# Four engine queues of a fused attention and butterfly block in a new order, with VectorE's small mixes placed elsewhere

**Profile.** The page is one execution under the profiler, slowest core; times in us unless marked ns, Lnnn a source line. Parts: engine busy times, 40 slices in busy tenths (PEclk is TensorE's granted clock), DMA queues, the critical chain, the costliest instruction groups (busy, mean ns, idle before and its releaser), DMA issues.

```text
span 144.1 us, 2517 instructions
## 1 busy us (share of the span) xinstructions
PE 130.4 (91%) x756; PEld 101.1 (70%) x756; DVE 102.1 (71%) x343; ACT 97.2 (67%) x194; POOL 98.0 (68%) x143
## 2 busy tenths in 40 slices
PE   3989989998659399997999999999999999999991
PEld 3659868895555178986759769649697387847880
DVE  4879699589999998889899797886919476100101
ACT  4056985979927534969598797779585988564130
POOL 7785775489928733999899889998896978200000
PEclk9999999999999956999999999999999999999999
DMA  4777002250000000000000100100022000120011
GB/s 141 242 276 190 14 11 80 65 162 2 0 5 0 0 0 2 0 0 5 0 0 0 73 5 0 73 2 0 2 74 76 0 0 0 73 77 0 18 55 73
DMA packets 7324, 6.46 MB, mean 45 GB/s; under 512 B 2654, under 2 KB 4876, under 8 KB 7312
## 3 DMA queue, kind: packets, MB, share of 16 engines
q1 hardware_dynamic: 7160, 6.18, 13.3%
q10 hardware_dynamic: 152, 0.13, 0.3%
HBM read 4.21 MB, written 2.11 MB: 44 GB/s over the span
## 4 chain that ended last, share of the span: by engine, by line
PE 73%; DVE 15%; ACT 6%; issue 3%; DMA 1%; DVEq 0%; ACTq 0%
PE bank L1325 21%; PE bank L1307 19%; PE bank L1187 7%; PE bank L1287 3%; DVE f L1059 3%; PE bank L1295 3%; PE bank L1231 2%; PE bank L1252 2%; DVE wmod_s L1043 2%; DVE qk L897 2%; PE bank L1199 2%; PE bank L1335 2%; PE bank L1321 2%; ACT e L644 1%; PE bank L1176 1%
## 5 line engine op out<-in xcount | busy, mean ns | idle before, releaser
L1325 PEld LDWEIGHTS bank<-w_down_g,act 128*128 128x128 f32 x256 | 30.3, 192 | 4.2 <-issue 4.0
L1325 PE MATMUL bank<-w_down_g,act 128*128 128x128 f32 x256 | 32.2, 278 | 0.0
L694 ACT ACTIVATE act<-bank,b_up 128x512 f32<-128x512 f32 x32 | 21.3, 686 | 13.6 <-PE bank L1307 13.4
L1307 PE MATMUL bank<-h3T,w_up 128*128 128x512 f32 x64 | 29.5, 593 | 0.0
L968 DVE TENSOR_TENSOR x<-bank,x 128x512 f32<-128x512 f32 x8 | 5.5, 689 | 22.3 <-PE bank L1325 22.3
L1307 PEld LDWEIGHTS bank<-h3T,w_up 128*128 128x128 f32 x64 | 11.2, 191 | 9.6 <-issue 9.1
L1187 PE MATMUL bank<-wp,hT 128*128 128x256 f32 x48 | 14.0, 431 | 2.8 <-DVE qk L897 2.8
L638 ACT ACTIVATE e<-bank,one 128x512 f32<-128x512 f32 x16 | 10.6, 683 | 7.1 <-PE bank L1187 7.1
L663 ACT ACTIVATE nh<-hs,nb,rs 128x128 f32<-128x128 f32 x32 | 13.2, 484 | 1.0 <-POOL nb L458 0.9
L415 POOL TENSOR_TENSOR n<-n,rep 128x512 f32<-128x512 f32 x8 | 10.2, 1272 | 5.3 <-PE bank L1199 5.3
L675 ACT ACTIVATE n<-x,nb,rs 128x128 f32<-128x128 f32 x32 | 13.0, 481 | 0.8 <-POOL nb L466 0.7
(11 more groups left out here) (155 smaller groups left out, 268.2 us busy)
## 6 DMA issues: line engine op xcount, KB each, us to landing
x<-L_attn_input_tensor_dram SPq DMA_DIRECT2D x8, 256.0 KB, 4.7
out_dram<-x SPq DMA_DIRECT2D x8, 256.0 KB, 2.0
rep<-rows_dram SPq DMA_DIRECT2D x4, 192.0 KB, 3.4
wmod_s<-in_L_wmod_dram SPq DMA_DIRECT2D x1, 256.0 KB, 3.0
q<-in_L_ffn_W_exp_dram SPq DMA_DIRECT2D x1, 256.0 KB, 3.1
wcon_s<-in_L_ffn_W_con_dram SPq DMA_DIRECT2D x1, 256.0 KB, 2.8
wmod_s<-in_L_wmod_dram ACTq DMA_DIRECT2D x1, 128.0 KB, 2.7
q<-in_L_attn_Wq_dram SPq DMA_DIRECT2D x1, 64.0 KB, 2.5
```

What stands on the lines that cost most here:

```text
L694: sc_e.activation(act[:, g % 2, c, :], bank[2 + u % 3][:, :], ACT.Gelu, bias=b_up[:, c:c + 1]).then_inc(gelu_done, 1)
L1307: pe.matmul(bank[2 + u % 3][:, :], w_up[:, c, :], h3T[:, g % 2, :], start=True, stop=True).then_inc(up_mm, 1)
L1325: ins = pe.matmul(to[:, t * P:(t + 1) * P], act[:, g % 2, c, t * P:(t + 1) * P], w_down_g[:, g // 2, c, :], start=False, stop=(c == CH - 1 ...
```

**Old kernel.**

| what | value |
|---|---|
| time, median of 3 runs | 146.71 us (145.63 to 148.31) |
| profiled execution | 145.96 us, its span 144.1 us |
| TensorE, matmuls | busy 130.4 us (91%) |
| VectorE | busy 102.1 us (71%) |
| ScalarE | busy 97.2 us (67%) |
| GpSimd | busy 98.0 us (68%) |
| load of Wd | issued at 7.31 us, 5.8 us to landing |
| load of W_exp, then b_exp | issued at 10.41 and 10.89 us, 3.1 and 3.5 us to landing |
| loads of up_weights, eight pieces | issued from 11.36 to 16.42 us |
| first query and key product on TensorE | starts at 13.80 us |

**Reference program.**

```python
mod = (silu(c) @ wmod).reshape(4, 6, 1, -1)          # sa, ca, ga, sb, cb, gb; ga, gb kept off zero
h = layernorm(x) * (1 + ca) + sa
q, k, v = elu(h @ Wq.T + bq) + 1, elu(h @ Wk.T + bk) + 1, h @ Wv.T + bv      # 16 heads of 8
kv = einsum('nshd,nshm->nhmd', k, v)
z = 1 / einsum('nlhd,nhd->nlh', q, k.sum(axis=1) + 1e-6)
hs = einsum('nlhd,nhmd,nlh->nlhm', q, kv, z).reshape(b, s, h) @ Wd.T + bd + h
x = x + ga * (layernorm(hs) * gamma + beta)
h = layernorm(x) * (1 + cb) + sb
h = gelu(butterfly(h @ W_exp + b_exp, up_weights, 512) + up_bias)   # 9 stages of 2x2 mixes
x = x + gb * (butterfly(h, down_weights, 512) @ W_con + b_con + down_bias)
```

**Change tried.** It puts the calls in all four engine queues in another order, and the two lists of bank uses with them. No instruction is added or taken out. VectorE's four mixes now stand between `save_ca()` and `save_kv(0)` (the fourth later), and `stats1(4)` ahead of them. On GpSimd `scale1(4)`, an rsqrt by power, comes ahead of `scale_r(0)`. On TensorE the transposes of Wd and W_exp come ahead of the rows of ca and the first query and key product, and the further steps are interleaved anew.

```diff
-TRANSPOSES = ("n0 n1 n2 r n3 w n4 n5 q0 q1 d n6 n7 q2 b q3 f0 f1 q4 q5 f2 f3 q6 q7 f4 f5 f6 f7").split()
+TRANSPOSES = ("n0 w n1 n2 n3 r n4 n5 q0 q1 n6 d n7 b q2 q3 f0 q4 f1 q5 f2 q6 f3 q7 f4 f5 f6 f7").split()
-PRODUCTS = ("i0 i1 i2 wd i3 k0 m0 a0 a1 k1 q0 m1 a2 k2 wu a3 m2 k3 m3 a4 a5 a6 a7").split()
+PRODUCTS = ("i0 wd i1 i2 i3 k0 m0 a0 a1 k1 q0 m1 wu a2 k2 a3 m2 k3 a4 m3 a5 a6 a7").split()
...
             columns()
             attention_diagonal()
+            scale1(4)
             scale_r(0)
             scale_r(1)
             divisor(0)
             divisor(1)
-            scale1(4)
             scale_r(2)
...
             gates()
+            stats1(4)
             save_ca()
+            mix0a()
+            phi(0)
             save_wp(2)
-            phi(0)
-            stats1(4)
+            product_low(0)
+            mix0b()
             phi(1)
-            product_low(0)
             save_wp(3)
+            mix1a()
+            product_low(1)
+            save_kv(0)
             phi(2)
-            save_kv(0)
-            product_low(1)
             divisors(0)
             divide(0)
             divisors(1)
             divide(1)
-            mix0a()
             phi(3)
             attention_out(0)
             product_top(1, r_dn)
             stats2(0)
             attention_out(1)
-            mix0b()
+            mix1b()
             save_kv(1)
-            mix1a()
             phi(4)
+            product_top(0, r_up)
+            divisors(2)
             stats2(1)
-            divisors(2)
-            mix1b()
+            divisors(3)
+            divide(2)
+            up_bias_sum()
+            divide(3)
             phi(5)
...
             c_transpose()
+            modulation1()
             warm(0)
-            warm(1)
-            modulation1()
-            biases()
             w_transposes()
             input_weights(0)
+            warm(1)
+            modulation2()
+            biases()
+            warm(2)
+            transposes1(0)
+            wd_transpose()
+            input_weights(1)
+            first_transposes()
             ca_rows()
-            transposes1(0)
+            qk_product(0, 0)
             transposes1(1)
-            input_weights(1)
-            warm(2)
-            qk_product(0, 0)
             qk_product(0, 1)
...
```

More of the change, by code:

```diff
@@ L542, in mixed0 @@
                 pool.tensor_tensor(w_down[:, :, :], q1[:, :, :], q2[:, :, :], ALU.add).then_inc(wdown_ready, 1)
+            bias_one()
             silu_copies()
-            bias_one()
             input_scale(1)
-            input_scale(2)
             scale1(0)
-            input_scale(3)
             scale1(1)
@@ L552, in _ @@
             scale1(3)
+            input_scale(2)
+            input_scale(3)
             columns()
             attention_diagonal()
+            scale1(4)
             scale_r(0)
@@ L563, in _ @@
             add_beta(2)
+            scale2(0)
             scale_r(3)
-            scale2(0)
             divisor(2)
@@ L568, in _ @@
             gated(0)
+            mix1(0, q1)
             scale2(1)
-            mix1(0, q1)
             mix1(1, q2)
             mixed1()
+            scale3(0)
             mix0(0, q1)
             mix0(1, q2)
-            scale3(0)
+            divisor(4)
             gated(1)
             mixed0()
-            scale_r(4)
+            scale2(2)
             gate_w_down(0)
             scale3(1)
-            divisor(4)
+            gated(2)
+            scale2(3)
             divisor(5)
-            scale2(2)
+            scale_r(4)
+            scale3(2)
             add_beta(3)
-            scale2(3)
-            gated(2)
+            divisor(6)
+            divisor(7)
             gated(3)
-            divisor(6)
-            scale3(2)
+            scale2(4)
+            scale_r(5)
+            gate_w_down(1)
             scale3(3)
-            scale_r(5)
             add_beta(4)
-            divisor(7)
-            scale_r(6)
[L595 to L601, removed]
+            gated(4)
+            scale2(5)
+            add_beta(5)
+            gated(5)
+            scale3(4)
+            scale_r(6)
             scale3(5)
@@ L604, in _ @@
             add_beta(6)
-            add_beta(7)
             scale2(6)
             gate_w_down(2)
+            gated(6)
             scale2(7)
-            gated(6)
+            scale3(6)
             gated(7)
-            scale3(6)
+            add_beta(7)
             scale3(7)
@@ L744, in _ @@
             tanh_c()
-            save_biases()
             save_wT()
             norm1(0, 2)
+            save_biases()
             norm1(1, 2)
+            save_wdT()
             save_n1T(0)
+            norm1(2, 0)
+            save_first()
+            norm1(3, 0)
             save_n1T(1)
-            norm1(2, 0)
             clamp(0, 0)
@@ L754, in _ @@
             exps(0)
-            norm1(3, 0)
             save_n1T(2)
             clamp(1, 0)
+            norm1(4, 0)
             clamp(1, 1)
             exps(1)
+            norm1(5, 0)
+            save_n1T(3)
             clamp(2, 0)
-            save_wdT()
+            clamp(2, 1)
             save_rows()
-            clamp(2, 1)
+            save_g(0)
             exps(2)
[L765 to L769, removed]
+            save_n1T(4)
+            norm1(6, 0)
+            save_n1T(5)
             clamp(3, 0)
             clamp(3, 1)
-            save_n1T(4)
             exps(3)
-            save_n1T(5)
             save_m(0)
             save_qT(0)
-            norm1(6, 0)
             save_qT(1)
+            clamp(4, 0)
+            clamp(4, 1)
             norm1(7, 0)
-            clamp(4, 0)
             save_g(1)
-            clamp(4, 1)
             exps(4)
+            save_n1T(6)
             save_rT()
+            clamp(5, 0)
             norm2(0)
-            save_n1T(6)
-            clamp(5, 0)
+            save_q0()
             clamp(5, 1)
+            save_n1T(7)
+            save_up_bias()
+            save_m(1)
             exps(5)
-            save_q0()
-            save_n1T(7)
+            clamp(6, 0)
+            save_qT(2)
             norm2(1)
-            save_m(1)
-            clamp(6, 0)
+            save_w_up()
             clamp(6, 1)
-            save_qT(2)
             exps(6)
             save_g(2)
+            save_qT(3)
             clamp(7, 0)
+            norm3(0)
             clamp(7, 1)
-            save_up_bias()
             exps(7)
             gelu_table()
-            norm3(0)
-            save_qT(3)
-            save_w_up()
             save_h3T(0)
+            save_g(3)
             gelu(0, 0)
             gelu(0, 1)
-            norm3(1)
+            save_m(2)
+            norm2(2)
             gelu(0, 2)
             gelu(0, 3)
-            save_g(3)
+            norm3(1)
+            save_qT(4)
             save_h3T(1)
-            save_m(2)
-            norm2(2)
             norm2(3)
-            save_qT(4)
-            save_m(3)
             gelu(1, 0)
@@ L822, in _ @@
             gelu(1, 2)
+            norm3(2)
             gelu(1, 3)
             save_qT(5)
-            norm3(2)
-            norm3(3)
             save_h3T(2)
-            save_h3T(3)
+            save_m(3)
             gelu(2, 0)
@@ L832, in _ @@
             norm2(4)
+            norm3(3)
+            gelu(2, 3)
+            save_qT(6)
+            save_h3T(3)
             norm2(5)
-            save_qT(6)
-            save_qT(7)
-            gelu(2, 3)
             gelu(3, 0)
             gelu(3, 1)
+            save_qT(7)
+            norm3(4)
             gelu(3, 2)
-            norm3(4)
             gelu(3, 3)
@@ L843, in _ @@
             save_h3T(4)
-            save_h3T(5)
             gelu(4, 0)
+            norm2(6)
             gelu(4, 1)
             gelu(4, 2)
-            norm2(6)
+            save_h3T(5)
+            gelu(4, 3)
             norm2(7)
-            gelu(4, 3)
             gelu(5, 0)
             gelu(5, 1)
+            norm3(6)
             gelu(5, 2)
             gelu(5, 3)
-            norm3(6)
+            save_h3T(6)
             norm3(7)
-            save_h3T(6)
             gelu(6, 0)
@@ L1109, in _ @@
             attention_out(1)
-            mix0b()
+            mix1b()
             save_kv(1)
-            mix1a()
             phi(4)
+            product_top(0, r_up)
+            divisors(2)
             stats2(1)
-            divisors(2)
-            mix1b()
+            divisors(3)
+            divide(2)
+            up_bias_sum()
+            divide(3)
             phi(5)
-            divide(2)
-            product_top(0, r_up)
             residual(0)
+            attention_out(2)
             phi(6)
-            divisors(3)
-            attention_out(2)
-            divide(3)
             save_kv(2)
+            attention_out(3)
             phi(7)
+            stats2(2)
+            divisors(4)
             residual(1)
-            up_bias_sum()
-            attention_out(3)
-            stats2(2)
```

(143 more changed lines are left out.)

**After the run.** The kernel now needs 3.9% less time.

The changed kernel takes 140.41 us (median of 4 runs, 140.26 to 140.66); the kernel before, run beside it, took 146.39 us. The ratio is 0.9609, with a 95% interval from 0.9562 to 0.9657. The profiled execution took 140.26 us, its span is 138.3 us. (Ratios leave disturbed runs out, so a median over all runs can lie a little above what its ratio gives.)

A forecast was written before the change was run, and what follows sets the result against it. The prediction took TensorE to bound the kernel from 71 us on, with VectorE holding it up before that. From 146.7 us it took 8.1 us off and added 2.0 us: 140.6 us, between 137.5 and 144.0 us.

The forecast's parts named there:

- The multiplies: VectorE's two groups of four multiplies, moved to 18 to 26 us, take 2 to 3 us in place of 7.9.
- The idle times and the clock: TensorE's two waits for phi (2.64 + 2.58 us) and 2.9 us lost to the clock go: 8.1 us off.
- The start: TensorE's start: 1 to 2 us idle for transposes of Wd and W_exp; with small waits, 2 us cost.
- The sum: Whole kernel: 146.7 - 8.1 + 2.0 = 140.6 us.
- The way to the other side: Moved multiplies wait for up_weights or meet GpSimd's 512-column products, TensorE idles 5 us, nothing is won: 147.5 us.

**Why the prediction was right, and which step was off.**

The prediction was 140.6 us, the median is 140.41 us. The main cause of the gain is the one it named: VectorE's two groups of four small multiplies, which phi (elu + 1) and so TensorE wait behind, no longer run beside GpSimd's 512-column products. They take 1.77 us in place of 7.91 us, and TensorE's idle time from 36 to 52 us fell from 5.48 us to nothing.

- **The multiplies.** It expected 2 to 3 us for both in place of 7.9 us; they took 0.86 + 0.91 = 1.77 us, the second group at 30 us and so later than the stretch of 18 to 26 us that was forecast. That it was the neighbours and not the order of everything else is shown from both sides. With the new order kept and the mixes alone put back, the groups took 2.91 and 4.77 us and the gain was gone (ratio 0.998 to the kernel before). With the old order kept but for GpSimd's long products, kept from beside the multiplies (three were put later, and the second group one step earlier), the groups took 0.86 and 0.88 us in their old stretch, and the ratio was 0.969, against 0.961 for the whole change. With the mixes (and what they need) alone moved to their new stretch it was 0.965. A held multiply took about 1.30 us in place of 0.27, one GpSimd product 1.27 us: it behaves as if it waited for a whole product. The Trainium skill, page "SBUF — State Buffer", section "Who interferes with whom", says that VectorE and GpSimd share a port pair that one instruction holds to its end, and counts this kind of multiply (`tensor_scalar`) among those that can need it. These rows agree with that. The rule makes no exception for the GpSimd instruction behind the rsqrt, and there the trace differs: four like multiplies took 1.10 us beside an rsqrt of 1.66 us, 0.28 us each, without a wait, so the measurement decides.
- **The idle times and the clock.** It took TensorE's two waits for phi, 2.64 + 2.58 us, and 2.9 us of speed lost to the clock behind them off the path, 8.1 us. TensorE's idle time from 36 to 52 us went from 5.48 us to nothing, and the granted clock from 52 to 62 us from 0.76 to 1.00; in all four runs of the changed kernel its mean was 0.998 or more. This term held. In the kernel before, the clock fell to 0.50 at 49.88 us, within the second wait, and stayed there to 56.71 us. Among the profiled executions it fell behind the start in those with the two long idle times (the kernel before, and the one with the mixes put back), and not in those where they were gone. But three runs with the mixes alone moved had a mean of 0.976 and were not profiled, so whether the idle time alone makes it fall stays open.
- **The start, the mis-sized term.** It allowed 2 us for the start and small waits, and counted the start's 1 to 2 us as a wait for the loads of Wd and W_exp. The size of the idle time was near (3.44 to 4.96 us in the first 20 us, so 1.5 us more), the cause was not: no wait for those loads is in the trace. TensorE waited 1.57 us for the modulation weights, because the identity products that used to stand there had moved back, and 0.45 us for ScalarE's copy of the transposed Wd. And a second cost was left out: TensorE worked at its lower speed until 18.28 us in place of 12.34 us. For the same instructions that is 0.8 us (modulation products), 0.8 us (second weight product), 0.6 us (identity products) and 0.5 us (transposes of Wd and W_exp, 0.42 and 1.06 in place of 0.30 and 0.64 us) more and 0.7 us (rows of ca) less, 2.0 us together. So the start cost about 3.5 us, and the first query and key product came at 19.0 us, not at the 16.5 us of the forecast. With the identity products put ahead of the modulation products, the time was 139.04 us and the first up product came 0.73 us earlier, which bears out the idle part; the lower speed stayed, until 17.78 us.
- **The sum.** Up to the first up product: 5.48 (idle) + 3.1 (clock: TensorE was busy for 6.2 us at 0.50) + 0.5 (smaller idle times: 0.2 from 20 to 36 us and 0.65 behind 62 us, less 0.4 between) - 1.5 (idle at the start) - 2.0 (lower speed) = 5.6 us. Measured: the product starts 5.35 us earlier (71.06 to 65.71 us) with 0.44 us of work already done that used to follow it, 5.8 us, and the median fell 5.98 us. The hit to 0.2 us owes something to luck, as errors cancel: about 1.5 us more cost at the start than was allowed, against some 1 us of gains that weren't counted (0.3 of idle time, 0.2 of clock, 0.5 of smaller idle times).
- **The way to the other side**, forecast at 147.5 us (the multiplies wait for up_weights or again meet 512-column products), didn't come about: they started at 21.61 and 30.08 us, and only one was held, for about 0.05 us.

**What to carry to other kernels.**

When a small VectorE instruction takes five times as long as the same form elsewhere, look at what GpSimd does in the same microsecond before anything else: moving either of the two aside is a change of order alone, and here it was worth 3 to 4%. A wait of a few microseconds on the bounding engine may cost more than its length, as the engine may come back at a lower speed (here two waits of 5.2 us together, then 6.2 us of work at half speed). And filler work at the front of a queue earns its place as long as the first load is on its way: count what it covers before moving it.

**What the runs showed of the hardware that was not expected.**

At the start the row of granted clock reads 1.00 from 0 us on, while the same product takes 1.62 us at 7.46 and 15.68 us and 0.81 us at 22.04 us in the changed kernel. So this row didn't show the lower speed at the start; durations of equal products did. The clock records in the trace say why: the first one, at full speed, begins at 18.28 us there (at 12.34 us in the kernel before), and the row counts a stretch without a record as 1.00. A mean of 1.00 therefore doesn't say that the start was fast. In the execution with the mixes put back the first record begins sooner, at 10.92 us (the bias products that take 1.64 us in the changed kernel took 0.91 us at 11.48 us), and the records show a fall to 0.50 from 14.33 to 17.74 us, as the second batch's weight product again took 1.62 us at 14.45 us. The Trainium skill, page "TensorE: Matmul & The Clock Gate", section "Seeing it yourself", warns that the records of the clock have been seen to be unreliable; here those that there are agree with the durations.

VectorE's multiply-and-add of two tensors met the same wait as the plain multiply: 0.35 us each beside an rsqrt, up to 1.35 us beside a 512-column product.
